# A fused layernorm, causal attention and gated MLP kernel: its transposes move from TensorE to DMA

## The diff under test

TensorE no longer transposes. The 16 own row tiles are transposed by DMA from `xno` to `xnq`; keys are transposed by DMA as they are loaded from `xn_s` (four transposes of 256 KB for each block of keys), so `kT_s` and its stores are gone; the weights of each unit (`pb` to `pT`) and the results (`yb` to `yT`) are transposed by DMA from SBUF to SBUF. All of them are issued by SyncE. The copies that ScalarE made after the transposes are gone too. ScalarE issues the loads of twelve own tiles; GpSimd issues the loads of values, queries and residuals and the stores of the output. The weights and their transposes have three buffers in place of two, scores have three pairs of PSUM banks in place of two, the stores of the own rows come at once after tile 15, and the loads of Wq and Wk come two hidden blocks earlier. The order of the matmuls is as before, but for the projections, which come one turn later.

```diff
+LAG = 2
+NP = 3
...
-TAKE = {UNIT[(t // 2, t)] + (6 if t < 2 else 3): t for t in range(NT)}
-PROJ = {n + 1: t for n, t in TAKE.items()}
+TAKE = {UNIT[(t // 2, t)] + LAG + (4 if t < 2 else 1): t for t in range(NT)}
+PROJ = {n + 2: t for n, t in TAKE.items()}
+STEPS = NU + LAG + 3
 
 
 def attention_order():
 
 
     order = []
-    for n in range(NU + 4):
+    for n in range(STEPS):
         if n < NU:
             order.append(("qk", n))
-        if 0 <= n - 1 < NU:
-            order.append(("pt", n - 1))
-        if 0 <= n - 2 < NU:
-            order.append(("av", n - 2))
-        if n in TAKE:
-            order.append(("yt", TAKE[n]))
+        if 0 <= n - LAG < NU:
+            order.append(("av", n - LAG))
         if n in PROJ:
             order.append(("vo", PROJ[n]))
...
-TRANS_RING = [w for w in ATT if w[0] in ("pt", "yt")]
-SLOT = {w: k % 2 for ring in (SCORE_RING, TRANS_RING) for k, w in enumerate(ring)}
-BEFORE = {w: ring[k - 2] for ring in (SCORE_RING, TRANS_RING) for k, w in enumerate(ring) if k >= 2}
+SLOT = {w: k % 3 for k, w in enumerate(SCORE_RING)}
+BEFORE = {w: SCORE_RING[k - 3] for k, w in enumerate(SCORE_RING) if k >= 3}
...
-    xnr = at("xnr", [128, 4, DM], BF16, WD + 32768)
-    kst = at("kst", [128, 4, DM], BF16, WD + 40960)
+    xnr = at("xnr", [128, 8, DM], BF16, WD + 32768)
...
-    pb = at("pb", [128, 2, DM], BF16, 172032)
-    pT = at("pT", [128, 2, 8, 128], BF16, 176128)
-    yb = at("yb", [128, 2, DM], BF16, R)
-    yT = at("yT", [128, 2, DC, 128], BF16, R + 4096)
-    gres = at("gres", [128, 2, DM], BF16, R + 8192)
-    xres = at("xres", [128, 2, DM], F32, R + 12288)
+    pb = at("pb", [128, NP, DM], BF16, 172032)
+    pT = at("pT", [128, NP, 8, 128], BF16, 178176)
+    yb = at("yb", [128, 2, DM], BF16, R + 4096)
+    yT = at("yT", [128, 2, DC, 128], BF16, R + 8192)
+    gres = at("gres", [128, 2, DM], BF16, R + 12288)
+    xres = at("xres", [128, 2, DM], F32, R + 16384)
 
...
+    def slot_of(w, cols):
+
+        if SLOT[w] == 2:
+            return pst[:, 0:cols]
+        return ps[:, SLOT[w] * 1024:SLOT[w] * 1024 + cols]
...
-            for x in range(8):
+            def load_keys(b, jj):
+
+                if b >= NKB:
+                    s.wait_ge(s_qk, LAST_UNIT[(b - NKB) // 2] + 1)
+                rows_stored(s, b)
+                s.dma_start_transpose(out=kbuf[b % NKB][:, jj, :, :],
+                                      in_=xn_s[b, jj]).then_inc(s_kl[b % NKB], 16)
+
+            for x in range(4):
                 load_rows(x)
             for w in ORDER:
                 if w[0] == "x":
                     x = w[1]
+                    if x < 16:
+                        s.wait_ge(s_norm, x + 1)
+                        s.dma_start_transpose(out=xnq[:, x, :, :],
+                                              in_=xno[:, x, :]).then_inc(s_tq[x // 4], 16)
                     if x < X1:
-                        if x + 8 < X1:
+                        if 16 <= x + 8 < X1:
                             load_rows(x + 8)
                     elif x + 3 < NX:
                         load_rows(x + 3)
+                    if x == 15:
+                        for own in range(16):
+                            store_rows(own)
                     if x >= 16:
-                        for own in range(3 * (x - 16), min(3 * (x - 16) + 3, 16)):
-                            store_rows(own)
                         store_rows(x)
-                        if x != 16 and x != X1:
-                            store_transposed(x - 1)
-                        if x - 16 < 16:
-                            store_transposed(x - 16)
                     if x == 16:
                         s.dma_start(out=maskb[:], in_=mask_h[:]).then_inc(s_mask, 16)
                 if w[0] == "d" and w[1] == 0:
-                    store_transposed(X1 - 1)
                     s.wait_ge(s_su, LAST_F + 1)
                     for k in range(3):
                         load_rows(X1 + k)
                 if w[0] == "d" and w[1] >= 1:
                     store_g(w[1] - 1)
                 if w == ("d", 1):
-                    start_keys(s)
-            store_transposed(NX - 1)
+                    s.wait_ge(s_su, LAST_F + 1)
+                    for part in range(8):
+                        load_keys(part // 4, part % 4)
...
+
+            parts = {}
+            for sb in range(1, 8):
+                first = LAST_UNIT[sb - 2] if sb >= 2 else 0
+                for part in range(8):
+                    parts.setdefault(first + part // 2, []).append((2 * sb + part // 4, part % 4))
+            for n in range(STEPS):
+                if n < NU:
+                    k, nb = n % NP, len(unit_blocks(n))
+                    s.wait_ge(s_ex, n + 1)
+                    if n >= NP:
+                        s.wait_ge(s_av, n - NP + 1)
+                    s.dma_start_transpose(out=pT[:, k, 0:4 * nb, :],
+                                          in_=pb[:, k, 0:512 * nb]).then_inc(s_pt[k], 16)
+                if n in TAKE:
+                    t = TAKE[n]
+                    f = PLACE[t]
+                    s.wait_ge(s_y, units_of_tile(t)[-1] + 1)
+                    if f >= 2:
+                        s.wait_ge(s_vo, f - 1)
+                    s.dma_start_transpose(out=yT[:, f % 2, :, :],
+                                          in_=yb[:, f % 2, :]).then_inc(s_yt[f % 2], 16)
+                for b, jj in parts.get(n, ()):
+                    load_keys(b, jj)
...
+            def load_queries(k):
+                g.wait_ge(s_qs, 64)
+                g.dma_start(out=qt[k][:].rearrange("p t c q -> p (t c q)"),
+                            in_=qT_s[k]).then_inc(s_ql[k], 16)
+
+            def load_values(b):
+
+                if b >= NKB:
+                    g.wait_ge(s_av, LAST_UNIT[(b - NKB) // 2] + 1)
+                rows_stored(g, b)
+                g.dma_start(out=xbuf[b % NKB][:],
+                            in_=xn_s[b].rearrange("j p d -> p j d")).then_inc(s_vl[b % NKB], 16)
+
+            def load_residual(f):
+                t = FIN[f]
+                if f >= 2:
+                    g.wait_ge(s_ad, f - 1)
+                g.dma_start(out=xres[:, f % 2, :], in_=xq_h[t]).then_inc(s_rl[f % 2], 16)
+                g.dma_start(out=gres[:, f % 2, :], in_=g_s[t]).then_inc(s_rl[f % 2], 16)
 
...
+                    if w[1] == 2:
+                        load_wqk(1)
                     if w[1] == 4:
-                        load_wqk(1)
-                    if w[1] == 6:
                         g.wait_ge(s_xo, 16 * 16)
...
+                if w == ("d", 1):
+                    g.wait_ge(s_su, LAST_F + 1)
+                    load_queries(0)
+                    load_values(0)
+
             g.wait_ge(s_su, NSTEP)
+            load_values(1)
+            load_queries(1)
             g.dma_start(out=wv[:].rearrange("p c e -> p (c e)"), in_=wv_h[:]).then_inc(s_wv, 16)
+            load_queries(2)
+            g.wait_ge(s_norm, NX)
+            for k in range(4):
+                g.wait_ge(s_xs2[k], 16 * (NX - X1) // 4)
+            for k in range(2):
+                g.wait_ge(s_gs[k], 16 * NT // 2)
+            load_residual(0)
+            load_residual(1)
+            load_values(2)
+            load_values(3)
+            load_queries(3)
+            for sb in range(8):
+                for f in (2 * sb, 2 * sb + 1):
+                    t = FIN[f]
+                    g.wait_ge(s_ad, f + 1)
+                    g.dma_start(out=out_h[t * 128:(t + 1) * 128, :],
+                                in_=sum_of(t)).then_inc(s_out[f % 2], 16)
+                    if f + 2 < NT:
+                        load_residual(f + 2)
+                if 2 * sb + 4 < NT:
+                    load_values(2 * sb + 4)
+                    load_values(2 * sb + 5)
+            for k in range(2):
+                g.wait_ge(s_out[k], 16 * NT // 2)
 
 
...
-                    dst = xno[:, x, :] if x < 16 else xnr[:, x % 4, :]
-                    if x >= 20:
-                        v.wait_ge(s_tt, x - 3)
-                        v.wait_ge(s_xs[x % 4], 16 * ((x - 16) // 4))
+                    dst = xno[:, x, :] if x < 16 else xnr[:, x % 8, :]
+                    if x >= 24:
+                        v.wait_ge(s_xs[x % 8], 16 * ((x - 16) // 8))
                 else:
                     k = x - X1
-                    src, dst = xst2[:, k % 3, :], xnr2[:, k % 2, :]
-                    if k >= 2:
-                        v.wait_ge(s_tt, x - 1)
-                        v.wait_ge(s_xs2[k % 2], 16 * (k // 2))
+                    src, dst = xst2[:, k % 3, :], xnr2[:, k % 4, :]
...
+            def load_own(x):
+                if x >= 8:
+                    a.wait_ge(s_norm, x - 7)
+                a.dma_start(out=xst[:, x % 8, :], in_=xq_h[x]).then_inc(s_xl[x % 8], 16)
+
+            for x in range(4, 8):
+                load_own(x)
             for w in ORDER:
                 if w[0] == "x":
                     x = w[1]
```

(211 more changed lines are left out.)

34 lines of the change are left out of this document (3 added, 31 removed).

## What the kernel has to compute

```python
xn = layernorm(x)                                   # rows of 1024, eps 1e-5
q, k, v = xn @ Wq, xn @ Wk, xn @ Wv
w = softmax(where(causal, -inf, q @ k.T) / 32)
s = w @ v
h = silu(xn @ wg.T) * (xn @ wu.T)                   # hidden size 3072
g = silu(h @ wd.T)
out = x + s * g
```

## Where the time went without the edit

| what | value |
|---|---|
| time, median of 3 runs (lowest, highest) | 1258.87 us (1258.76, 1259.59) |
| profiled execution: time, span of its slowest core | 1257.85 us, 1256.3 us |
| TensorE matmul busy | 1190.4 us, 95% of the span, 6304 instructions |
| of it, all transposes (lines 782, 898, 926), 1184 instructions | 92.9 us in the records |
| VectorE, ScalarE, GpSimd busy | 478.5, 334.6, 91.3 us |
| TensorE waits, in total: for `xno` (L557), for `hact` (L580) | 22.5 us in 10 waits, 21.3 us in 3 waits |
| reduce of a unit's scores, exponential of a unit, mean | 1.17 us (L604), 1.05 us (L738) |
| last down product of the chain ends; attention takes the rest of the span | 675.7 us; 580.6 us |
| stretch 60 to 190 us: TensorE busy, mean busy share of the 16 DMA engines | 105.7 us of 130 us, 0.81 |
| stretch 0 to 60 us: the same | 35.8 us of 60 us, 0.80 |
| stretch 705 to 1060 us (attention): the same | 355.0 us of 355 us, 0.25 |

### Its profile

One profiled execution on the slowest core, in us unless ns is written; L12 is line 12 of the kernel. 1 busy time (PEld: TensorE's weight loads), 2 busy tenths in 40 slices (PEclk: granted clock), 3 DMA queues, 4 the chain that ended last, 5 costly groups with the idle time before them and its releaser, 6 DMA issues.

```text
span 1256.3 us, 18037 instructions; the slowest of 8 cores (1241.6 to 1256.3 us)
## 1 busy us (share of the span) xinstructions
PE 1190.4 (95%) x6304; PEld 571.9 (46%) x6304; DVE 478.5 (38%) x728; ACT 334.6 (27%) x490; POOL 91.3 (7%) x163
## 2 busy tenths in 40 slices
PE   4899949999999999999999899999999999999997
PEld 2444414444444444444444344444444444444443
DVE  3544314344443122231112243444444444444445
ACT  2322212222322211111113233233332332333331
POOL 2212112111121000110000000000000000000000
PEclk9999979999999999999999899999999999999999
DMA  9629999964944391754335930221112122314143
GB/s 224 194 70 188 182 249 175 232 139 148 240 99 89 70 164 31 238 181 126 121 97 88 292 113 19 94 84 42 68 68 85 68 68 84 135 67 152 62 158 118
DMA packets 53463, 160.85 MB, mean 128 GB/s; under 512 B 5376, under 2 KB 5376, under 8 KB 49536
## 3 DMA queue, kind: packets, MB, share of 16 engines
q1 hardware_dynamic: 49056, 134.53, 35.6%
q0 software_dynamic: 4320, 25.17, 12.7%
HBM read 134.51 MB, written 50.33 MB: 147 GB/s over the span
## 4 chain that ended last, share of the span: by engine, by line
PE 86%; DMA 7%; DVE 3%; SPq 2%; issue 1%; ACT 0%; POOL 0%; DVEq 0%; POOLq 0%; ACTq 0%
PE ps L914 19%; PE ps L888 18%; PE ps L842 13%; PE ps L797 11%; PE ps L802 10%; PE ps L828 4%; PE ps L937 4%; DMA kT_s<-kst 3%; PE pst L898 2%; PE ps L813 2%; PE pst L782 2%; DMA xbuf<-xn_s 2%; DMA xn_s<-xno 1%; DMA xst<-xq 1%; DVE bn L538 1%
## 5 line engine op out<-in xcount | busy, mean ns | idle before, releaser
L914 PE MATMUL ps<-xbuf,pT 128*128 128x512 bf16 x1088 | 248.3, 381 | 7.7 <-DMA xbuf<-xn_s 6.0
L888 PE MATMUL ps<-kbuf,qt 128*128 128x512 bf16 x1088 | 246.4, 379 | 0.0
L797 PE MATMUL ps<-xnq,wgu_b 128*128 128x512 bf16 x768 | 190.8, 393 | 22.5 <-DVE hact L580 21.3
L802 PE MATMUL ps<-xnq,wgu_b 128*128 128x512 bf16 x768 | 184.2, 383 | 0.0
L842 PE MATMUL ps<-wd_b,hact 128*128 128x512 bf16 x768 | 168.4, 379 | 1.2 <-DVE hact L580 1.2
L888 PEld LDWEIGHTS ps<-kbuf,qt 128*128 128x128 bf16 x1088 | 106.1, 98 | 126.7 <-issue 0.5
L748 ACT ACTIVATE pT<-pst 128x1024 bf16<-128x1024 bf16 (+1 forms) x72 | 70.3, 977 | 333.8 <-PE pst L898 333.8
L914 PEld LDWEIGHTS ps<-xbuf,pT 128*128 128x128 bf16 x1088 | 103.7, 98 | 120.7 <-issue 10.3
L580 DVE TENSOR_TENSOR hact<-silu,ps 128x512 bf16<-128x512 bf16 x96 | 65.4, 686 | 206.1 <-PE ps L802 206.1
L797 PEld LDWEIGHTS ps<-xnq,wgu_b 128*128 128x128 bf16 x768 | 75.8, 100 | 112.9 <-issue 32.5
L604 DVE TENSOR_REDUCE mx<-ps 128x1 f32<-128x1024 f32 (+1 forms) x72 | 83.9, 1165 | 109.6 <-PE ps L888 108.0
(11 more groups left out here) (47 smaller groups left out, 621.8 us busy)
## 6 DMA issues: line engine op xcount, KB each, us to landing
xst<-xo SPq DMA_DIRECT2D x48, 512.0 KB, 6.4
kbuf<-kT_s SPq DMA_DIRECT2D x16, 1024.0 KB, 7.1
xbuf<-xn_s SPq DMA_DIRECT2D x16, 1024.0 KB, 7.8
wgu_b<-wgu POOLq DMA_DIRECT2D x24, 512.0 KB, 12.0
xn_s<-xnr SPq DMA_DIRECT2D x48, 256.0 KB, 6.9
kT_s<-kst SPq DMA_DIRECT2D x48, 256.0 KB, 6.2
xst<-xq SPq DMA_DIRECT2D x16, 512.0 KB, 12.4
xres<-xq SPq DMA_DIRECT2D x16, 512.0 KB, 4.3
```

The source lines that it names most:

```text
L797: ins = t.matmul(ps[:, lo:lo + 512], wgu[:, hb % WG, 0, c, :], xnq[:, 4 * qb:4 * qb + 4, c, :], start=(c == 0), stop=(c == DC - 1))
L802: ins = t.matmul(ps[:, lo + 512:lo + 1024], wgu[:, hb % WG, 1, c, :], xnq[:, 4 * qb:4 * qb + 4, c, :], start=(c == 0), stop=(c == DC - 1))
L888: ins = t.matmul(ps[:, lo + 512 * i:lo + 512 * (i + 1)], qt[grp][:, tile % 4, c, :], kbuf[slot][:, :, c, :], start=(c == 0), stop=(c == DC ...
L914: ins = t.matmul(ps[:, 2048 + hf * 512:2048 + (hf + 1) * 512], pT[:, n % 2, 4 * i + jj, :], xbuf[slot][:, jj, hf * 512:(hf + 1) * 512], st ...
```

## Timing with the edit

Change in run time: +2.3%.

The changed kernel is slower. Its ratio to the kernel before is 1.0227, with a 95% interval of 1.0126 to 1.0328: 1281.0, 1285.7 and 1296.4 us against 1258.8 to 1259.6 us. (Of each kernel one execution is left out of this, in which the cores of one die had a lower granted clock and took longer.) The profiled execution took 1280.96 us, with a span of 1279.3 us on the slowest core (1255.6 us on the fastest). In the table, the core of each column is the slowest of that kernel.

The account below looks back on a forecast made before the run. The prediction took TensorE to bound the kernel nearly everywhere (busy for 95% of the span). Its sum was 1259 - 60 - 14 + 14 = about 1199 us; it predicted 1200 us, range 1168 to 1330, chance 0.64 for faster.

Parts of the forecast that it names:

- attention stretched to 720 us by transposes one after the other: Attention: 144 transposes run serially at about 5 us each, time about 1365 us; chance of slower 0.33.
- The work saved: TensorE's transposes leave the path: 38 us in attention, 22 us for the 48 other row tiles, 60 us together.
- The head: Start of the kernel: the first matmuls wait for a transpose by DMA, some 6 us added.
- The 14 us between 60 and 190 us: Of 24 us TensorE idle there, 14 us come back: the transposed-key store goes, the own-row store comes earlier.
- The reckoning for attention: Attention: SyncE's queue carries 144 transposes, mostly 256 KB, over 580 us, 4.0 us each, and must keep up.
- one transpose of up to 8 us hides behind the products: Attention, between a unit's scores and weighted sum: 13.8 us of pieces, about 3 us taken by reduce and exponential.
- the forecast allowed 8: End of the kernel: the last two units wait for a transpose by DMA, 8 us added.

## Review

### Why the prediction was wrong

The forecast was 1200 us, faster; the change was slower by 2.3% (interval 1.3% to 3.3%). The measured times lie inside the stated range of 1168 to 1330 us, but not by the mechanism that its upper part stood for, attention stretched to 720 us by transposes one after the other: attention took 597 us, against 581 us before.

**Main cause.** A transpose by DMA shares the 16 engines with every load in flight, and the change put transposes on the path just where the loads are thickest: at the head of the kernel and where attention opens. Away from loads it is short, 2.7 us for an own tile. Beside them it took up to 37 us to land. TensorE's idle time grew by 85 us against 62 us of work saved. With the 16 own tiles alone given back to TensorE, the kernel was faster than the one before by 1.0% (interval 0.7% to 1.3%); so the own tiles' transposes turn a small gain into a loss, and cost 41 us by the ratios. In that run TensorE still waited 63 us for transposes in attention on the slowest core (48.0 us for weights, 9.9 for keys, 5.1 for results): that is where most of the rest of the forecast gain went.

**The work saved was right.** The forecast took 60 us off TensorE; its busy time fell by 62 us, and attention away from its opening and its end runs products back to back, but for 3.4 us. The close match is in part luck. All 148 groups of eight transposes at 0.45 us make 67 us; the forecast left out those of the 16 own tiles (7 us), and about 5 us came back, by this estimate, because products behind the long waits ran at the lower clock (granted clock from 677 us on 0.95 in place of 0.99).

**The head was the first step that failed.** The forecast gave 6 us to the first products' wait for a DMA transpose. The first product of the MLP started at 59.1 us in place of 22, 35 us more idle time in the first 60 us. Own tiles were also normalized 5 us later, because their loads came from two queues at once (with ScalarE's held back this delay was gone); the rest is the transposes. With the later own rows and all weight blocks but the first held back until four tiles were transposed, the first product started at 22 us again; with only GpSimd's weight loads held back, at 32 to 35 us.

**The 14 us between 60 and 190 us.** The forecast took them off, since stores that VectorE had to wait for would go or come earlier. The old wait, for VectorE behind a crowded DMA, did go: with the own tiles on TensorE that stretch was idle for 6 us in place of 24. In the changed kernel new waits for own tiles took its place (29 us idle).

**The reckoning for attention used the wrong measure.** It asked whether SyncE's queue could issue 144 transposes in 580 us, one each 4.0 us, and saw the danger in a steady 5 us each. A transpose mostly lands in 3 to 5 us, and the steady state keeps up. What failed is the step that one transpose of up to 8 us hides behind the products "if none queues before it", which put the opening at nothing. The first transpose of attention had none before it in its own queue, and landed after 24.9 us, because GpSimd issues value, query, Wv and residual loads in the same 7 us: with Wv and most loads behind it deferred, TensorE waited 2.8 to 4.6 us for it over the cores, in place of 18.3 to 22.6 us. The second did have something before it. The program puts two transposes of keys between them, whose issue held SyncE for 33 us beside these loads (3 to 5 us with the loads deferred); the second unit's weights were ready at 691 us, and their transpose was issued at 723.5 us. TensorE waited 22.5 us for the first and 8.6 us for the second; transposed keys and results cost it 13 us more near the end, where the forecast allowed 8.

**The sum with what was measured.** The head took 35 us in place of 6, the stretch from 60 to 190 us was idle for 5 us more in place of 14 us less, and from 677 us on there were 45 us more in place of 8: 1199 + 29 + 19 + 37 = 1284 us, against 1281 us in the profiled execution.

**How the loads do it.** Two effects are shown. First, queues take turns by packet: from 716 to 723 us there were 519 packets of 256 bytes against 520 large ones, and with the weight loads moved to ScalarE's queue 1006 against 1014 in 12 us at 330 GB/s. So a transpose, cut into 1024 packets, needs as many turns as 4 MB of loads in packets of 4096 bytes. The Trainium skill, "DMA: Bandwidth & Descriptors", section "Queues, rings and completion order", states this: each engine goes round between its queues packet by packet. The trace agrees. The opening of attention in the changed kernel shows no more than this: in the 25 us from the issue of the first weights' transpose on, the DMA moved 242 to 288 GB/s on all eight cores, with GpSimd's queue at 96 to 99% of the engines' time and SyncE's at 3 to 7%. Second, beside loads of GpSimd's queue the DMA as a whole can break down: 54 GB/s from 26 to 42 us, and 95 GB/s in the same place with ScalarE's loads held back, against 289 GB/s with GpSimd's held back. Plain copies in place of converting ones did not cure it (first product at 41 to 49 us); another queue for the same plain copies did (330 GB/s), though the taking of turns still kept the first product to 35 to 36 us. Why these loads and transposes hold each other up stays open; beside the deferred load of Wv four cores showed it (46 to 106 GB/s) and four did not (208 to 230 GB/s).

The Trainium skill, "Advanced Engine Details and Errata", section "X-Bar Transpose (TRN2)", has transposes as fast as ordinary DMAs. The run that held the other loads back comes near that (2.7 us for 256 KB with nothing beside it, against 2.1 us for a plain store of that size in the changed kernel). Beside a full queue it does not hold: there 1006 packets of transposes moved 0.26 MB while 1014 packets of plain loads moved 3.70 MB. In the breakdown the loads are slow too: two of 512 KB, issued at the head beside the transpose that took 37 us, landed after 31 us.

### What to carry to other kernels

Price a transpose by DMA by the loads that will be in flight beside it, not by its own latency: count its packets against theirs, stretch by stretch. Look also at what stands before it in its own queue, since the issue of a single transpose can hold that queue (14 to 21 us beside loads in the changed kernel, mostly 1.2 us elsewhere). Where a stage opens with a burst of loads and its first product needs the transpose, a transpose on TensorE that costs 0.45 us for eight blocks is cheaper than the wait. A total of queue time against stage time says only that the steady state keeps up.

### What was not expected of the hardware

- A packet of 256 bytes took 18 ns where nothing else was in flight, and 18 ns too from 716 to 723 us, where the queues took turns, but typically about 0.5 us from 24 to 32 us, in the breakdown.
- The collapse differs from core to core under the same program: the first product of the changed kernel started at 44 to 59 us, and its spans reach from 1255.6 to 1279.3 us.
- Loading plain weights from ScalarE's queue beside transposes kept 330 GB/s at the head (18 to 30 us); from GpSimd's queue, with converting loads, the changed kernel had 54 GB/s there (26 to 42 us).
